# Forming Silu on scalar with its own table in place of vector's product with a Tanh, in the expert stage of a two-layer transformer kernel

## The chip, the cores and the metric

The kernel runs on one core of a Trainium2 chip. The metric is the time of one execution in microseconds, the median over several runs. A core has five engines with a queue each: TensorE (PE; its weight loads are PEld), vector (DVE), scalar (ACT), POOL (GpSimd) and SyncE (SP), which issues most DMAs. They wait for each other by semaphores alone.

## The reference, cut to what matters

Eight batches of 256 tokens with 128 features go through two layers: windowed attention, a quantised feed-forward network with a convolution and a Silu, a linear attention, and a mixture of 16 experts with a shared one. The change touches the last:

```python
g = jnp.einsum('nh,ehm->enm', x, w_gate)
u = jnp.einsum('nh,ehm->enm', x, w_up)
inter = jax.nn.silu(g) * u
y_e = jnp.einsum('enm,emh->enh', inter, w_down)
y = jnp.einsum('ne,enh->nh', combine, y_e)
shared = jnp.dot(jax.nn.silu(jnp.dot(x, sw_gate)) * jnp.dot(x, sw_up), sw_down)
return (y + shared).reshape(orig_shape)
```

`combine` holds each token's four normalised routing weights, times 2.5. Elsewhere the reference has softmax (an Exp), a sigmoid (formed from a Tanh) and the feed-forward Silu (formed from a Tanh too).

## The kernel before

Every engine runs its own program of nine iterations, t = 0 to 8. Iteration t works on three batches at once: the first attention of batch t (`stage1`), everything after it for batch t - 1 (`stage2`), and the projections and row scores of batch t + 1 (`nxt`). Iterations 2 to 6 are one hardware loop, the others are written out. Iteration 7 has no `nxt`, iteration 8 has only `stage2`, for batch 7. The order on each engine is the order of the calls, written by hand; `have(engine, name, b, k)` is a wait on the semaphore `name`.

TensorE's order in an iteration: turn the feed-forward input, parts of `mix` (L818), key scores in eight banks k (a mask matmul L711, then eight matmuls L714; bank k waits for the Exp of bank k - 2, `probs`), values (L733) and feed-forward work between them, the projection of queries and keys for the next batch (`qk_proj`, L670 and L671), the linear attention, the gate and up products of chunks 0 and 1, and then `experts`: eight row scores of the next batch (a mask matmul L686, then L691), with gate and up (L859, L860) of chunks 2 to 8, `turn_weights` (L867), `combine` (L879) and `down` (L891) between them. The first row score waits for `qk_rows`: the parts of queries and keys, which SyncE (L266, L271) and scalar (L478) spread over partitions by DMA after the projection.

Scalar's order in an iteration: casts for the feed-forward input (L492, L495, L498), four Identities (`ffn_mid`, L505), Exp of banks 0 and 1 (`exps`, L486), Tanh (L512), Exp of banks 2 and 3, Tanh, four more Exps, casts, the casts of queries and keys (L465), more casts, the logits' Tanh (L545), and then the experts' Tanh of chunks 0 to 8 (`experts`, L552) with the casts of routing weights (L568, L560).

The expert stage works in nine chunks of 128 hidden columns (eight with two experts each, chunk 8 the shared one), whose gate and up products lie beside each other in one of three PSUM banks (`R`, `RING` = 3). For each chunk scalar writes `gth = tanh(gate / 2)`, vector forms `ga = (gth + 1) * gate` (`gate`, L1336), which is twice the Silu, and then `inter = ga * up` (`gate_by_up`, L1342, or L1345 for chunk 8). The factor of two is taken back by 0.5 in the routing weights (`comb`) and in chunk 8. POOL multiplies chunks 0 to 7 by the routing weights (`weigh`, L416).

Vector computes those weights in `route`, a chain of 21 small steps, each of which waits for the one before. `between` puts other work of vector between its steps: the products of chunks 0 to 2 and, where there is a next batch, the first two row maxima (L1121). Chunks 3 to 8 follow behind `route`.

Of the kernel before, what the change touches and what calls it, by code (L numbers as in the profile page):

```python
# [17 lines left out]
ALU = mybir.AluOpType  # L18
ACT = mybir.ActivationFunctionType
AX = mybir.AxisListType  # L20

P = 128
B, S = 8, 256
# [16 lines left out]
EC = E * M1 // P  # L40
MC = EC + 1
# [24 lines left out]
         "g_ps": 1, "g_sb": 1, "p_ps": 4, "p_sb": 4, "u_slot": 1, "m_ps": 1, "m_sb": 1,  # L66
         "x3T_ps": 1, "x3T_sb": 1, "a_ps": 1, "x3": T, "x4T_ps": 1, "x4T_sb": 1,
         "lg_ps": 1, "lg_th": 1, "gate": 21, "cT_ps": 1, "cT_sb": 1,
         "gu_ps": MC, "cb_ps": EC // 2, "cb_sb": EC // 2, "g_th": MC, "m_a": MC, "m_b": MC, "m_c": EC, "y_ps": 1, "out_sb": 1}
for _p in ("l1", "l2", "l3", "l4"):  # L70
    COUNT.update({_p + "_st": T, _p + "_mv": T, _p + "_ve": 1, _p + "_rs": 1, _p + "_xn": T})

# [1 line left out]
def layers_kernel(nc, a, out):  # L74
    ctx = ExitStack()
    with ctx:
        def sb(name, shape, dt=F32):
            return ctx.enter_context(nc.sbuf_tensor(name, shape, dt))
# [110 lines left out]
        wsel, comb, cr1, cr2 = (sb(n, [P, T, E]) for n in ("wsel", "comb", "cr1", "cr2"))  # L189
        cparts = sb("cparts", [P, T, PARTS, 32], BF16)  # L190
        cT = sb("cT", [96, S], BF16)
        gth = sb("gth", [P, RING, S])
        ga = sb("ga", [P, RING, S])
        cbs = sb("cbs", [P, 4, S])
        inter = sb("inter", [P, MC, S])
# [259 lines left out]
        def _(act):  # L455
# [92 lines left out]
            def experts(b, c):  # L548
                have(act, "gu_ps", b, c)

                have(act, "m_a", b, c - RING) if c >= RING else have(act, "m_a", b - 1)
                nc.scalar.activation(gth[:, c % RING, :], R[c % RING][:, 0:S], ACT.Tanh, scale=0.5)\  # L552
                    .then_inc(sem["g_th"], 1)

            def weights(b, k):

# [519 lines left out]
        def _(dve):  # L1076
# [183 lines left out]
            def route(b, rows, quant):  # L1260

                n = [0]
                between = {6: lambda: gate(b, 0), 7: lambda: gate_by_up(b, 0),
                           9: lambda: gate(b, 1), 10: lambda: gate_by_up(b, 1), 12: lambda: quant is None or ffn_max(quant),
                           16: lambda: rows is None or row_max(rows, 0), 18: lambda: gate(b, 2),
                           19: lambda: rows is None or row_max(rows, 1), 20: lambda: gate_by_up(b, 2)}

                def link(ins, wait=True):  # L1270
                    ins.then_inc(sem["gate"], 1)
                    n[0] += 1
                    if n[0] in between:
                        between[n[0]]()
                    if wait and n[0] < COUNT["gate"]:
                        if n[0] in (6, 8, 11, 14):
                            dve.drain()
                        else:
                            have(dve, "gate", b, n[0] - 1)

                have(dve, "lg_th", b)
                link(v.scalar_tensor_tensor(out=sc[:, :, :], in0=lth[:, :, :], scalar=0.5,
                                            in1=gbh[:, None, :].broadcast_to([P, T, E]), op0=ALU.mult, op1=ALU.add))
                pairs = sc[:, :, :].rearrange("p t (g a b) -> p (t g) a b", g=GROUPS, b=2)
                link(v.tensor_tensor(pair_sum[:, :, :], pairs[:, :, :, 0], pairs[:, :, :, 1], ALU.add), False)
                link(v.tensor_tensor(pair_max[:, :, :], pairs[:, :, :, 0], pairs[:, :, :, 1], ALU.max))
                link(v.tensor_tensor(cross[:, :], pair_max[:, :, 0], pair_max[:, :, 1], ALU.add), False)
                link(v.tensor_tensor(same[:, :], pair_sum[:, :, 0], pair_sum[:, :, 1], ALU.max))
                link(v.tensor_tensor(gsum[:, :, 0:GROUPS], cross[:, :].rearrange("p (t g) -> p t g", t=T),
                                     same[:, :].rearrange("p (t g) -> p t g", t=T), ALU.max))  # L1290
                for t in range(T):
                    ins = v.max(gtop[:, t, :], gsum[:, t, :])
                link(ins)
                link(v.tensor_copy(repg[:, :, 0:TOPG], gtop[:, :, 0:TOPG]))
                for t in range(T):
                    ins = v.match_replace(gmark[:, t, :], repg[:, t, :], gsum[:, t, :], PICKED)
                link(ins)
                link(v.tensor_scalar(gsel[:, :, :], gmark[:, :, 0:GROUPS], PICKED, None, ALU.is_equal))
                for t in range(T):
                    ins = v.tensor_tensor(emask[:, t, 0:E].rearrange("p (g e) -> p g e", g=GROUPS),  # L1300
                                          sc[:, t, :].rearrange("p (g e) -> p g e", g=GROUPS),
                                          gsel[:, t, :, None].broadcast_to([P, GROUPS, EG]), ALU.mult)
                link(ins)
                for t in range(T):
                    ins = v.max(etop[:, t, :], emask[:, t, :])
                link(ins)
                link(v.tensor_copy(repe[:, :, 0:TOPK], etop[:, :, 0:TOPK]), False)
                link(v.tensor_reduce(tsum[:, :], etop[:, :, 0:TOPK], AX.X, ALU.add))
                link(v.tensor_scalar(trec[:, :], tsum[:, :], 1e-20, None, ALU.add), False)
                for t in range(T):  # L1310
                    ins = v.match_replace(emark[:, t, :], repe[:, t, :], emask[:, t, :], PICKED)
                link(ins)
                link(v.reciprocal(tnorm[:, :], trec[:, :]), False)
                link(v.scalar_tensor_tensor(out=wsel[:, :, :], in0=emark[:, :, 0:E], scalar=PICKED, in1=emask[:, :, 0:E],
                                            op0=ALU.is_equal, op1=ALU.mult))
                for t in range(T):
                    ins = v.tensor_scalar(comb[:, t, :], wsel[:, t, :], tnorm[:, t:t + 1], 0.5 * GSCALE,
                                          ALU.mult, ALU.mult)
                link(ins)
                have(dve, "cT_ps", b - 1)  # L1320
                link(v.tensor_copy(cparts[:, :, 0, 0:E], comb[:, :, :]))
                v.tensor_tensor(cr1[:, :, :], comb[:, :, :], cparts[:, :, 0, 0:E], ALU.subtract).then_inc(s_gate2, 1)
                dve.wait_ge(s_gate2, 3 * b + 1)
                v.tensor_copy(cparts[:, :, 1, 0:E], cr1[:, :, :]).then_inc(s_gate2, 1)
                dve.wait_ge(s_gate2, 3 * b + 2)
                v.tensor_tensor(cr2[:, :, :], cr1[:, :, :], cparts[:, :, 1, 0:E], ALU.subtract).then_inc(s_gate2, 1)
                dve.wait_ge(s_gate2, 3 * b + 3)
                link(v.tensor_copy(cparts[:, :, 2, 0:E], cr2[:, :, :]))
                assert n[0] == COUNT["gate"], n[0]

            def gate(b, c):

                have(dve, "g_th", b, c)
                if c == 0:
                    have(dve, "y_ps", b - 1)
                v.scalar_tensor_tensor(out=ga[:, c % RING, :], in0=gth[:, c % RING, :], scalar=1.0,  # L1336
                                       in1=R[c % RING][:, 0:S], op0=ALU.add, op1=ALU.mult).then_inc(sem["m_a"], 1)

            def gate_by_up(b, c):
                have(dve, "m_a", b, c)  # L1340
                if c < EC:
                    v.tensor_tensor(inter[:, c, :], ga[:, c % RING, :], R[c % RING][:, S:2 * S], ALU.mult)\  # L1342
                        .then_inc(sem["m_b"], 1)
                else:
                    v.scalar_tensor_tensor(out=inter[:, c, :], in0=ga[:, c % RING, :], scalar=0.5,  # L1345
                                           in1=R[c % RING][:, S:2 * S], op0=ALU.mult, op1=ALU.mult).then_inc(sem["m_b"], 1)

            def finish(b):
                have(dve, "y_ps", b)
# [113 lines left out]
            def iteration(t, stage1=True, stage2=True, nxt=True, second=False):  # L1463
# [41 lines left out]
                    norm_apply("l2", x1, t)  # L1505
                if stage2:
                    route(t - 1, t + 1 if nxt else None, t if stage1 else None)
                    gate(t - 1, 3)
                    gate(t - 1, 4)
                    for c in (3, 4):  # L1510
                        gate_by_up(t - 1, c)
                        if nxt:
                            row_max(t + 1, c - 1)
                    for c in range(AHEAD, MC):
                        gate(t - 1, c)
                        if nxt:
                            row_max(t + 1, c - 1)
                        gate_by_up(t - 1, c)
                        if stage1 and c == AHEAD:
                            ffn_quant(t)  # L1520
                else:
                    ffn_max(t)
                    ffn_quant(t)
                    setup_sum_rows()
                    for k in range(8):
                        row_max(t + 1, k)
# [74 lines left out]
```

## Time and profile before

| | |
|---|---|
| median of 3 runs | 491.95 us |
| the runs | 490.1, 491.95, 498.76 us |
| profiled execution, span from first to last instruction | 489.1 us |
| mean granted TensorE clock | 0.923 |
| busy: TensorE, its weight loads, vector, scalar, POOL | 404.5, 295.6, 335.6, 175.2, 115.7 us |

The profiled execution has no time of its own beside its span: what lies around the span can only be read from the runs, of which the fastest is 1.0 us longer and the median 2.9 us. Times in the rows are microseconds from the start of the span. Idle time of an engine matters only where another one waits for it.

### The profile page before, as it was taken

How to read it: one execution, taken by the hardware profiler on the slowest of the kernel's cores; microseconds unless marked ns; L12 is line 12 of the kernel's file. 1: busy time of each engine (PE TensorE's matmuls, PEld its weight loads, DVE VectorE, ACT ScalarE, POOL GpSimd, SP SyncE). 2: the span in 40 equal slices, each digit the busy share in tenths (PEclk: the TensorE clock that was granted, in tenths of full speed). 3: DMA queues.
4: the chain of work that ended last, by engine and by line, in shares of the span. 5: the costliest groups of instructions: out<-in, count | busy, mean ns of one | idle time of the engine just before them, and what ended most of it. 6: DMA issues, size and time to landing. Idle time of an engine off the chain costs nothing.

```text
span 489.1 us, 14112 instructions
## 1 busy us (share of the span) xinstructions
PE 404.5 (83%) x5356; PEld 295.6 (60%) x5356; DVE 335.6 (69%) x1122; ACT 175.2 (36%) x378; POOL 115.7 (24%) x182
## 2 busy tenths in 40 slices
PE   3277978996999699969998799959995999875567
PEld 2245724774787368736875487727873677564446
DVE  4844366777787678775887578757876686677454
ACT  1211430542454235432545146414542353333023
POOL 4600030131413231231215041504131310130104
PEclk9999997899999889997999799969998899989579
DMA  4640075015001500070005200340015000000000
GB/s 136 181 137 3 3 97 157 6 26 76 1 14 24 77 2 12 7 83 7 12 0 68 28 8 5 44 52 0 12 22 53 0 13 3 2 1 12 0 1 13
DMA packets 25251, 17.09 MB, mean 35 GB/s; under 512 B 2945, under 2 KB 23937, under 8 KB 25217
## 3 DMA queue, kind: packets, MB, share of 16 engines
q1 hardware_dynamic: 22176, 12.96, 15.6%
q10 hardware_dynamic: 3040, 3.67, 3.6%
q8 instruction: 22, 0.36, 0.3%
q14 instruction: 13, 0.10, 0.1%
HBM read 9.02 MB, written 1.05 MB: 21 GB/s over the span
## 4 chain that ended last, share of the span: by engine, by line
PE 50%; issue 14%; DMA 11%; DVE 10%; SPq 9%; ACT 2%; POOL 2%; DVEq 0%; POOLq 0%; ACTq 0%
DMA K<-parts_s 10%; PE F L891 6%; PE A L714 4%; PE M L859 4%; PE A L691 4%; PE A L711 3%; SPq L266 3%; SPq L271 3%; PE M L818 3%; PE O L733 3%; PE F L859 3%; PE A L686 3%; PE M L860 3%; PE F L860 2%; SPq L295 2%
## 5 line engine op out<-in xcount | busy, mean ns | idle before, releaser
L416 POOL TENSOR_TENSOR inter<-inter,cbs 128x256 f32<-128x256 f32 x64 | 44.8, 726 | 132.9 <-ACT cbs L560 119.2
L384 POOL TENSOR_TENSOR l_ve_s<-l_mv_s,eps 128x2 f32<-128x2 f32 x32 | 8.3, 259 | 209.5 <-DVE l_mv_s L1091 209.5
L686 PE MATMUL A<-mask_s,identb 128*128 128x384 bf16 x64 | 25.9, 404 | 32.2 <-DMA K<-parts_s 29.1
L486 ACT ACTIVATE PT<-A 128x512 f32<-128x512 f32 x64 | 37.3, 594 | 35.4 <-PE A L714 34.7
L1121 DVE TENSOR_REDUCE mx<-A 128x4 f32<-128x384 f32 x64 | 35.5, 555 | 19.6 <-PE A L691 19.2
L891 PE MATMUL F<-md_s,inter 128*128 128x128 f32 x288 | 42.9, 283 | 1.1 <-POOL inter L416 1.0
L891 PEld LDWEIGHTS F<-md_s,inter 128*128 128x128 f32 x288 | 37.5, 191 | 5.8 <-POOL inter L416 3.7
L818 PE MATMUL M<-PG,AT 128*128 128x128 f32 x256 | 37.0, 292 | 0.0
L859 PE MATMUL M<-x4T,mg_s 128*128 128x256 f32 x96 | 36.0, 461 | 0.4 <-DVE inter L1342 0.4
L1096 DVE TENSOR_SCALAR l_xn_s<-x_s,l_mv_s,l_rs_s 128x128 f32<-128x128 f32 x64 | 25.1, 432 | 16.1 <-POOL l_rs_s L387 16.0
L818 PEld LDWEIGHTS M<-PG,AT 128*128 128x128 f32 x256 | 33.6, 205 | 0.5
L552 ACT ACTIVATE gth<-M 128x256 f32<-128x256 f32 x48 | 18.4, 383 | 42.2 <-PE M L860 42.2
L809 PE MATMUL F<-BV,G 128*128 128x512 f32 x64 | 31.5, 596 | 1.1 <-ACT PG L528 0.6
L860 PE MATMUL M<-x4T,mu_s 128*128 128x256 f32 x96 | 31.8, 416 | 0.0
L686 PEld LDWEIGHTS A<-mask_s,identb 128*128 128x128 bf16 x64 | 6.9, 108 | 38.9 <-issue 29.6
L691 PEld LDWEIGHTS A<-K,Q 48*32 48x32 bf16 x1024 | 15.2, 103 | 23.1 <-issue 23.1
L552 ACT ACTIVATE gth<-F 128x256 f32<-128x256 f32 x24 | 9.3, 386 | 53.4 <-PE F L860 52.9
L1336 DVE SCALAR_TENSOR_TENSOR ga<-gth,M 128x256 f32<-128x256 f32 x48 | 19.9, 417 | 12.2 <-ACT gth L552 12.0
L714 PEld LDWEIGHTS A<-Q,K 50*128 50x128 bf16 x512 | 18.3, 95 | 15.6 <-issue 15.6
L691 PE MATMUL A<-K,Q 48*32 48x96 bf16 x1024 | 26.3, 231 | 0.0
L711 PE MATMUL A<-mask_t,identb 128*128 128x512 bf16 x64 | 24.8, 388 | 1.6 <-DMA Q<-nhl 1.6
L528 ACT ACTIVATE PG<-F 128x512 f32<-128x512 f32 x32 | 19.0, 597 | 19.4 <-PE F L809 19.4
(230 smaller groups left out, 890.2 us busy)
## 6 DMA issues: line engine op xcount, KB each, us to landing
Q<-parts_s SPq DMA_DIRECT2D x40, 64.0 KB
K<-parts_s SPq DMA_DIRECT2D x40, 64.0 KB
x_s<-in_x SPq DMA_DIRECT2D x8, 128.0 KB, 6.1
ctxT_s<-in_ctxT SPq DMA_DIRECT2D x8, 128.0 KB, 5.8
ctx_all<-in_ctxT SPq DMA_DIRECT2D x1, 1024.0 KB, 8.0
ctxn<-in_ctx SPq DMA_DIRECT2D x8, 128.0 KB, 5.7
out<-y SPq DMA_DIRECT2D x8, 128.0 KB, 1.9
mg_s<-in_mg SPq DMA_DIRECT2D x1, 576.0 KB, 7.2
```

The costliest lines, as they stand in the source:

```text
L416: pool.tensor_tensor(inter[:, c, :], inter[:, c, :], cbs[:, c % 4, :], ALU.mult)\
L486: nc.scalar.activation(PT[:, n % 2, 8 * (k % 2):8 * (k % 2) + 8, :].rearrange("p h q -> p (h q)"), A[k % 2][:, :], ACT.Exp).then_inc(sem[" ...
L686: pe.matmul(bank[:, 0:HG * KT], identb[:, :], mask_s[:, t:t + 1, :].broadcast_to([P, HG, KT]), start=True, stop=False, skip_group_check=True)
L691: tile = pe.matmul(bank[QT * j:QT * j + QT, KT * h:KT * h + KT], Q[0:ROWS, HG * hg + h, q0:q0 + QT], K[0:ROWS, HG * hg + h, q0:q0 + KT], s ...
L711: pe.matmul(bank[:, :], identb[:, :], mask_t[:, min(n, 1):min(n, 1) + 1, :].broadcast_to([P, 8, WIN]), start=True, stop=False, skip_group_ ...
L714: last = pe.matmul(bank[:, WIN * h:WIN * h + WIN], K[:, 8 * half + h, WIN * n:WIN * n + KEYS], Q[:, 8 * half + h, WIN * n:WIN * n + WIN], ...
L809: pe.matmul(F[1 - k % 2][:, :], G[:, :], BV[:, 4 * k:4 * k + 4, :], start=True, stop=True)\
L818: pe.matmul(MB[0][:, 0:P], AT[:, h, :], PG[:, h, :], start=(h == 0), stop=False)
L859: pe.matmul(bank[:, 0:S], mg[:, c, :], x4T[:, :], start=True, stop=True)
L860: pe.matmul(bank[:, S:2 * S], mu[:, c, :], x4T[:, :], start=True, stop=True)\
L891: last = pe.matmul(Y[:, P * t:P * t + P], inter[:, c, P * t:P * t + P], md[:, c, :], start=(c == 0 and t == 0), stop=(c == MC - 1), skip_g ...
L1121: v.tensor_reduce(mx[:, HG * hg:HG * hg + HG, t], A[(k + 1) % 2][:, 0:HG * KT] .rearrange("p (h c) -> p h c", c=KT), AX.X, ALU.max).then_i ...
```

## The change

Scalar applies Silu to the gate product and writes `ga` itself. Vector's `gate` and the tile `gth` are gone, and `gate_by_up` waits for scalar's Silu (`g_silu`). The factors of 0.5 in the routing weights and in chunk 8 go. Scalar's wait before it overwrites a slot of `ga` is now on `m_b` (the product with up) and no longer on `m_a` (the product that is gone). Exp and Silu are functions of different tables of scalar; Tanh was used beside Exp without another load. The loads aren't written in the kernel: they are placed when it is built, two in a batch.

```diff
-         ... "g_th": MC, "m_a": MC, "m_b": MC, ...
+         ... "g_silu": MC, "m_b": MC, ...
-        gth = sb("gth", [P, RING, S])
             def experts(b, c):
                 have(act, "gu_ps", b, c)
-                have(act, "m_a", b, c - RING) if c >= RING else have(act, "m_a", b - 1)
-                nc.scalar.activation(gth[:, c % RING, :], R[c % RING][:, 0:S], ACT.Tanh, scale=0.5)\
-                    .then_inc(sem["g_th"], 1)
+                have(act, "m_b", b, c - RING) if c >= RING else have(act, "m_b", b - 1)
+                nc.scalar.activation(ga[:, c % RING, :], R[c % RING][:, 0:S], ACT.Silu).then_inc(sem["g_silu"], 1)
...
-                between = {6: lambda: gate(b, 0), 7: lambda: gate_by_up(b, 0),
-                           9: lambda: gate(b, 1), 10: lambda: gate_by_up(b, 1), 12: lambda: quant is None or ffn_max(quant),
-                           16: lambda: rows is None or row_max(rows, 0), 18: lambda: gate(b, 2),
-                           19: lambda: rows is None or row_max(rows, 1), 20: lambda: gate_by_up(b, 2)}
+                between = {7: lambda: gate_by_up(b, 0), 10: lambda: gate_by_up(b, 1), 12: lambda: quant is None or ffn_max(quant),
+                           16: lambda: rows is None or row_max(rows, 0), 19: lambda: rows is None or row_max(rows, 1), 20: lambda: gate_by_up(b, 2)}
...
-                    ins = v.tensor_scalar(comb[:, t, :], wsel[:, t, :], tnorm[:, t:t + 1], 0.5 * GSCALE,
+                    ins = v.tensor_scalar(comb[:, t, :], wsel[:, t, :], tnorm[:, t:t + 1], GSCALE,
...
-            def gate(b, c):
-
-                have(dve, "g_th", b, c)
+            def gate_by_up(b, c):
+
+                have(dve, "g_silu", b, c)
                 if c == 0:
                     have(dve, "y_ps", b - 1)
-                v.scalar_tensor_tensor(out=ga[:, c % RING, :], in0=gth[:, c % RING, :], scalar=1.0,
-                                       in1=R[c % RING][:, 0:S], op0=ALU.add, op1=ALU.mult).then_inc(sem["m_a"], 1)
-
-            def gate_by_up(b, c):
-                have(dve, "m_a", b, c)
-                if c < EC:
-                    v.tensor_tensor(inter[:, c, :], ga[:, c % RING, :], R[c % RING][:, S:2 * S], ALU.mult)\
-                        .then_inc(sem["m_b"], 1)
-                else:
-                    v.scalar_tensor_tensor(out=inter[:, c, :], in0=ga[:, c % RING, :], scalar=0.5,
-                                           in1=R[c % RING][:, S:2 * S], op0=ALU.mult, op1=ALU.mult).then_inc(sem["m_b"], 1)
+                v.tensor_tensor(inter[:, c, :], ga[:, c % RING, :], R[c % RING][:, S:2 * S], ALU.mult)\
+                    .then_inc(sem["m_b"], 1)
...
                     route(t - 1, t + 1 if nxt else None, t if stage1 else None)
-                    gate(t - 1, 3)
-                    gate(t - 1, 4)
                     for c in (3, 4):
                         gate_by_up(t - 1, c)
                         if nxt:
                             row_max(t + 1, c - 1)
                     for c in range(AHEAD, MC):
-                        gate(t - 1, c)
+                        gate_by_up(t - 1, c)
                         if nxt:
                             row_max(t + 1, c - 1)
-                        gate_by_up(t - 1, c)
                         if stage1 and c == AHEAD:
                             ffn_quant(t)
```

## Rows read from the trace of the kernel before

**Rows 1.** The page, part 1: busy time and share of each engine.

```profile
PE 404.5 (83%) x5356; PEld 295.6 (60%) x5356; DVE 335.6 (69%) x1122; ACT 175.2 (36%) x378; POOL 115.7 (24%) x182
```

**Rows 2.** Chain of waits, iterations 4 and 5: start, duration, what.

```profile
263.48 8.65 DMA K<-parts_s
...
314.98 9.01 DMA K<-parts_s
```

**Rows 3.** Timeline, iteration 4: start, duration, engine, line, operation, [idle before].

```profile
272.25 0.50 PE L686 MATMUL A<-mask_s,identb 128*128 128x384 bf16 x1 [5.19 <-DMA K<-parts_s]
...
277.80 0.18 DVE L1328 CAST cparts<-cr 128x32 bf16<-128x32 f32 x1
...
279.44 0.31 PE L867 MATMUL M<-identb,cparts 128*96 128x128 bf16 x2
```

**Rows 4.** Busy time by stretch, with instructions (x) and granted clock.

```profile
273.00:303.00 30.00, 30.00 (x449) 22.56 (x437) 23.43 (x67) 13.28 (x28) 7.26 (x10) 0.93 0.02 5
431.00:434.00 3.00, 3.00 (x11) 2.27 (x12) 1.23 (x4) 0.69 (x2) 0.00 (x0) 0.50 0.00 0
477.00:480.00 3.00, 2.53 (x15) 1.84 (x15) 1.38 (x5) 1.74 (x4) 0.92 (x2) 1.00 0.00 0
```

The columns of rows 4 are the stretch, its length, the busy time of PE, PEld, DVE, ACT and POOL, the clock, the DMA share and GB/s.

**Rows 5.** Timeline, batch 6 in its expert stage (iteration 7), scalar, vector and TensorE.

```profile
423.13 0.19 ACT L545 ACTIVATE lth<-M 128x32 f32<-128x32 f32 x1
...
425.14 0.40 DVE L1342 TENSOR_TENSOR inter<-ga,M 128x256 f32<-128x256 f32 x1
...
426.24 0.42 DVE L1336 SCALAR_TENSOR_TENSOR ga<-gth,M 128x256 f32<-128x256 f32 x1
426.58 0.16 DVE L1298 TENSOR_SCALAR gsel<-gmark 128x8 f32<-128x8 f32 x1
...
430.96 0.45 PE L867 MATMUL M<-identb,cparts 128*96 128x128 bf16 x2 [2.66 <-DVE cparts L1328]
...
435.20 0.71 PE L891 MATMUL F<-md_s,inter 128*128 128x128 f32 x4 [0.21 <-POOL inter L416]
```

**Rows 6.** Timeline, batch 7 in its expert stage (iteration 8), the same three engines.

```profile
471.87 0.39 ACT L552 ACTIVATE gth<-M 128x256 f32<-128x256 f32 x1 [1.21 <-PE M L860]
...
472.29 0.42 DVE L1336 SCALAR_TENSOR_TENSOR ga<-gth,M 128x256 f32<-128x256 f32 x1
...
472.75 0.42 DVE L1342 TENSOR_TENSOR inter<-ga,M 128x256 f32<-128x256 f32 x1
...
476.86 0.31 PE L867 MATMUL M<-identb,cparts 128*96 128x128 bf16 x2 [2.43 <-DVE cparts L1328]
...
479.86 0.71 PE L891 MATMUL F<-md_s,inter 128*128 128x128 f32 x4 [0.47 <-POOL inter L416]
```

**Rows 7.** Groups by line: xcount, then busy us, mean ns, idle before.

```profile
L486 ACT ACTIVATE PT<-A 128x512 f32<-128x512 f32 x64 | 37.3, 594 | 35.4 <-PE A L714 34.7
L1336 DVE SCALAR_TENSOR_TENSOR ga<-gth,M 128x256 f32<-128x256 f32 x48 | 19.9, 417 | 12.2 <-ACT gth L552 12.0
```

**Rows 8.** Timeline, start of the Exps in iterations 2, 5 and 7, scalar and TensorE.

```profile
139.82 1.08 ACT L505 ACTIVATE hc<-hs,columns_s 128x256 f32<-128x256 f32 x2
...
140.80 1.05 ACT L486 ACTIVATE PT<-A 128x512 f32<-128x512 f32 x2
...
141.75 0.38 PE L711 MATMUL A<-mask_t,identb 128*128 128x512 bf16 x1
...
291.09 0.38 ACT L495 ACTIVATE q1T<-F 128x256 bf16<-128x256 bf16 x1 [2.20 <-PE F L750]
...
400.82 1.25 ACT L486 ACTIVATE PT<-A 128x512 f32<-128x512 f32 x2 [0.37 <-PE A L714]
...
402.36 0.38 PE L711 MATMUL A<-mask_t,identb 128*128 128x512 bf16 x1
```

**Rows 9.** Timeline of scalar at the program's start: the one table load.

```profile
1.83 1.28 ACT L579 ACT_TABLE_LOAD   x1 [1.83 <-issue]
7.83 0.20 ACT L579 ACTIVATE bqs<-columns_s 128x1 f32<-128x1 f32 x1 [4.71 <-DMA bo_s<-in_bo]
```

More of the change, by code:

```diff
@@ L68 @@
          "lg_ps": 1, "lg_th": 1, "gate": 21, "cT_ps": 1, "cT_sb": 1,
-         "gu_ps": MC, "cb_ps": EC // 2, "cb_sb": EC // 2, "g_th": MC, "m_a": MC, "m_b": MC, "m_c": EC, "y_ps": 1, "out_sb": 1}
+         "gu_ps": MC, "cb_ps": EC // 2, "cb_sb": EC // 2, "g_silu": MC, "m_b": MC, "m_c": EC, "y_ps": 1, "out_sb": 1}
 for _p in ("l1", "l2", "l3", "l4"):
```

## The prediction

> **What bounds the kernel now.** I read the busy shares first, then the chain of waits, then the timeline of one batch, engine by engine. TensorE is busy 83% of the span, vector 69%, scalar 36% [rows 1], but what counts is who waits for whom. The chain of waits repeats itself with each steady batch: TensorE's work in a row, then the projection of queries and keys, scalar's casts, SyncE's issues, the DMA that spreads keys over partitions, and TensorE again [rows 2]. One period is 51.5 us (from 263.48 to 314.98 in the DMA rows). TensorE sits idle 5.19 us before the first mask matmul of row scores, until that DMA lands [rows 3]; from there on it has no gap (busy for the whole 30 us from 273 to 303 [rows 4]). So inside a steady batch a microsecond counts only if it is added to TensorE's unbroken run; work taken from vector or scalar that TensorE doesn't wait for is worth nothing. The two last batches differ: batch 6 is routed with no row scores beside it, batch 7 with nothing beside it at all, and there TensorE waits 2.66 and 2.43 us for vector's routing weights [rows 5, 6].
>
> **Part 1, vector's gate product.** 72 products go (48 read one pair of banks, 24 the third), of about 417 ns, so 30.0 us of vector's busy time [rows 7]. The 72 Tanh of about 0.39 us become 72 Silu of the same shape [rows 6]; no row shows a Silu, so I take the Tanh's time for it (the bounds, 0.3 us less and 0.3 us more, lie in steady batches inside the slack below). The factor 0.5 that goes from the routing weights and from chunk 8 leaves one instruction in the place of another: 0 us.
>
> In steady batches none of the 30 us is on the path. Between the DMA's landing and the end of the expert stage TensorE waits neither for vector nor for POOL. The cover is TensorE's own work; vector's routing ends at 277.98 and TensorE comes to it at 279.44 [rows 3], 1.46 us later. Value taken: 0.
>
> In batch 6 the routing chain is on the path [rows 5]. The products of chunks 0, 1 and 2 stand in it. For chunk 1 the link after it starts 0.34 us after the product (426.24 to 426.58); chunk 2 has the same order, so both come off: 0.68 us, less if the links' own latency shows (bounds 0.3 to 0.8). Chunk 0 gives nothing, as the Silu has to wait for its table (part 3). In batch 7 [rows 6] chunk 0 no longer holds up the links behind it, and what ends last next is the Silu of chunk 1, there at 472.26 (471.87 + 0.39), where `gate_by_up` of chunk 1 now starts at 472.75: about 0.45 us gained at that point, and 0.34 us more at chunk 2: 0.79 us. The bounds are 0.4 and 1.2 us.
>
> A shorter wait may also save TensorE's clock. After the wait of 2.66 us in batch 6 the granted clock is 0.50 for 431 to 434 us; after the one of 2.43 us in batch 7 it is 1.00 [rows 4]. From the turn of the weights to the first `down` matmul it is 4.24 us in batch 6 (430.96 to 435.20) and 3.00 us in batch 7 (476.86 to 479.86) [rows 5, 6]. The wait in batch 6 becomes about 2.0 us, below the one that cost nothing, so I take a gain of 1.24 us; the other bound is 0.
>
> **Part 2, the table load ahead of Exp.** Today one load serves the whole program: 1283 ns [rows 9]. It also shows that a load goes ahead of what its activation waits for: it is done at 3.11 us and the activation starts at 7.83, when a DMA has landed. With Silu at the end of each batch, the first Exp of the next one needs its own table. Scalar's order there is four Identities, two Exps, Tanh, two Exps, Tanh. In iteration 2 the Identities end at 140.90, where the first Exp has already begun, at 140.80 [rows 8]: no idle time stands before it, so nothing hides the load. Its price is 1.28 us and the overlap of neighbours that it breaks (two Exps of 594 ns [rows 7] take 1.05 us together, so 0.14 us): 1.42 us. The first Exp now ends at 141.39. TensorE needs it for the third score bank, whose mask matmul starts at 141.75 [rows 8]; scalar's result reaches another engine in 0.03 us (472.26 to 472.29 [rows 6]), I allow 0.06, and the slack is 0.30 us. So TensorE's run grows by 1.12 us. Nothing takes it back later: I followed the seam on, and the second Tanh comes about 1.1 us later too, with vector's product done before TensorE's transposes; the projection and the DMA move along. The low bound is 1.28 - 0.30 = 0.98 us; the high one, if the load also lets scalar run empty for as long as 0.4 us, 1.5 us.
>
> Which batches pay it? Iterations 2 to 6 have the same seam (the first Exp straight behind the Identities, in all five): 5 x 1.12 = 5.6 us. In iteration 7, with no row scores ahead of it, scalar is idle 0.37 us before its Exp at 400.82 [rows 8]: load from 400.45 to 401.73, Exp done at 402.33, needed at 402.36, so 0 to 0.1 us; I take 0.1. Iteration 1 has had no Silu, and the last one has no Exp. If Tanh can't be had from Silu's table, the feed-forward Tanh of batch 7 pays a load as well, about 1 us. I take 0, with 1 us in the range.
>
> **Part 3, the table load ahead of Silu.** It stands between the logits' Tanh and the first Silu. In batch 6 Tanh ends at 423.32 [rows 5]: load to about 424.7, Silu done at 425.1, just when `gate_by_up` of chunk 0 starts now (425.14): 0 us. A steady batch has the same order and 1.46 us of slack behind it (above): hidden. Chunks 1 to 8 find their table loaded. Scalar's new wait, for `m_b` in place of `m_a`, has behind it scalar's casts of weights and then the experts' POOL products; but the matmul that it also waits for has waited for the same `m_b` already, so 0 us.
>
> **Sum.** Of the profiled execution, whose span is 489.1 us: 5.6 + 0.1 - 0.68 - 0.79 - 1.24 = + 3.0 us, so 492.1. Its span lies 1.0 us under the fastest run and 2.9 under the median; the median of 491.95 becomes 495.0. About 2%, or 9.8 us, is what a measurement of this kernel can tell from no change. With all bounds at one end the sum is 489.1 + 4.9 + 0 - 0.8 - 1.2 - 1.24 = 490.8, at the other 489.1 + 7.5 + 0.5 - 0.3 - 0.4 + 1 = 497.4; beside the median that is 493.7 to 500.3.
>
> **Rivals.**
> (a) A switch costs twice its record. Rows 9 can't exclude it: the activation behind the one load waited 4.7 us for a DMA. Then the seam costs 2.57 + 0.14 - 0.30 = 2.41 us. Five make 12.0; iteration 7 pays 1.3; in batch 6 the Silu comes 1.3 us late and takes 0.68 and the clock's gain away, + 0.6; batch 7 gives 0.79. Together + 13.1, so 502.2 in the profile and 505 beside the median: slower by 2.7%. It passes 9.8 us from about 1.9 us a seam on. For it: nothing in this trace shows an activation at work right behind a load. Against it: the record itself is 1.28 us. Chance 0.14. The Trainium skill ("ScalarE: Activation LUTs", section on what ACT_TABLE_LOAD costs) gives 1283 ns and a drain of about 1380 ns for each switch; by that rule the sum would be about 505, and the trace agrees with its first half alone, 1283 ns.
> (b) The load is placed where scalar idles, ahead of the copies that open a batch: scalar waits 2.20 us there [rows 8]. Then Part 2 is 0 and the sum is - 2.7: 489.3 beside the median. For it: the load of rows 9 ran ahead of its wait. Against it: copies and Identities ran under the present table without one of their own, so nothing needs the new one before Exp. Chance 0.10.
> (c) The change doesn't do what it says: a load more or fewer per batch (a Tanh that switches too). One more exposed in each of seven batches makes + 7, so 502. Chance 0.06.
> (d) Vector's relief is worth more, since the lists of waits hide late links in steady batches: 0.4 us in each of six gives -2.4, so 492.6, inside my range. Chance 0.05.
>
> **How the numbers follow.** My forecast has 0.65, its own range is 492.5 to 500. To hold the time 8 times in 10 the range takes in (b), (d) and an intermediate switch cost (1.8 us a seam, 3.4 us more, and its share of batch 6 give 500 to 502): 489 to 502. Slower by over 2%: (a) and a little of (c), 0.16; faster by over 2%, below 482: 0.02, as even (b) is far from it; within 2%: 0.82.
>
> **What would show it.** Right: loads of 1.28 us, 13 more of them; scalar without idle time before the load that precedes Exp; a new idle time of TensorE of about 1.1 us at the third mask matmul of L711 in iterations 2 to 6, released by scalar's PT; the period up from 51.5 to 52.6 us; the idle time before row scores still about 5 us by the DMA; TensorE's waits for routing weights in the last batches down to about 2.0 and 1.7 us, the first with no slow clock behind it. Wrong: gaps between load and Exp (rival a), loads behind `x1k` or ahead of the copies (rival b), a wait at another bank, or a period that shrinks. The key DMA is the one term that jitters by itself: 8.65 and 9.01 us in two neighbouring batches [rows 2].

## The result and the profile after

The changed kernel takes 504.18 us in the median of 4 runs (502.26 to 512.27), the kernel before 493.24 us (4 runs, 490.1 to 498.76); the ratio is 1.020, with an interval of 1.012 to 1.029. A second set of runs gave 1.017 (1.011 to 1.024) against a median of 494.55 us: on 494.6 us that is 8.6 us (5.6 to 11.7) more, where 3.0 us were forecast. Runs of one and the same program lie up to 16 us apart here, so the verdicts below rest on ratios with their intervals, and where the profiles are compared, on the stretches between fixed points of TensorE's order. The ratios leave out every run more than 1.5% above the fastest of its kernel.

The page of the changed kernel, parts 1 and 2 (busy time; the clock in 40 slices), answers to [rows 1]:

```profile
PE 405.6 (81%) x5356; PEld 296.6 (59%) x5356; DVE 316.0 (63%) x1050; ACT 191.1 (38%) x391; POOL 112.9 (23%) x182
...
PEclk9657999598899969997999899988999799989569
```

Vector has lost 19.6 us of busy time (72 instructions, not 30.0 us as forecast: the records of the lost products add up to 30.0 us, but they overlapped those of their neighbours). Scalar has gained 15.9 us, TensorE works as long as before (405.6 and 404.5 us); the span grew by 11.1 us. So TensorE waits more or runs more often at the lower of its two clock levels. The groups of scalar's instructions (lines, busy us, mean ns):

```profile
L551 ACT ACTIVATE ga<-M 128x256 f32<-128x256 f32 x48 | 17.6, 382 | 34.2 <-PE M L858 34.1
L551 ACT ACT_TABLE_LOAD x7 | 9.0, 1283 | 0.1
L485 ACT ACT_TABLE_LOAD x6 | 7.7, 1283 | 0.1
L577 ACT ACT_TABLE_LOAD x1 | 1.3, 1283 | 1.8 <-issue 1.8
```

Thirteen loads came in, seven ahead of Silu and six ahead of Exp, 1283 ns each, and a Silu lasts as long as the Tanh did. No load stands in the last iteration: its Tanh was served beside Silu. The load of L577 is the one of [rows 9]. The seam of iteration 4 is next, scalar and then TensorE (timeline), and answers to [rows 8]:

```profile
251.21 2.08 ACT L504 ACTIVATE hc<-hs,columns_s 128x256 f32<-128x256 f32 x4 [1.01 <-DVE hs L1181]
253.31 1.28 ACT L485 ACT_TABLE_LOAD   x1
254.60 1.08 ACT L485 ACTIVATE PT<-A 128x512 f32<-128x512 f32 x2
...
253.15 1.16 PE L816 MATMUL M<-PG,AT 128*128 128x128 f32 x8
255.26 0.39 PE L709 MATMUL A<-mask_t,identb 128*128 128x512 bf16 x1 [0.95 <-ACT PT L485]
```

The reader is to see three things. The load begins as the Identities end (251.21 + 2.08 = 253.29), with no idle time to hide it. The Exp begins 0.01 us after the load has ended, at 254.60, so a switch costs its record and no more. And TensorE's third mask matmul now waits 0.95 us for the Exp. The list of TensorE's waits (us in total, times, the longest) shows it as a group of five, beside its two waits for DMAs, which were 29.1 and 1.6 us in the kernel before:

```profile
PE A L684 <- DMA K<-parts_s: 31.0, 6, 5.6
...
PE A L709 <- DMA Q<-nhl: 6.0, 2, 4.6
PE A L709 <- ACT PT L485: 4.7, 5, 1.0
```

Of the 6.0 us, 4.6 stand in iteration 1; what they are is said below.

For a comparison that no clock disturbs I took the stretch from the first mask matmul of the key scores (L709) to the projection (L668). In iterations 2 to 6 it lasts 13.42 us in the kernel before, each time, and 14.54 us in the changed one, each time: 1.12 us, five times 5.6 us, as forecast. It lasts 14.54 us in the second trace of the changed kernel too. The other stretch of a batch, from the first row score to the key scores, is not as steady: 20.79 to 22.62 us for the row scores of iterations 1 to 5 in the kernel before and 21.15 to 22.65 us in the changed one.

The expert stage of batch 6 and of batch 7 answers to [rows 5] and [rows 6] (timeline, vector and TensorE):

```profile
436.17 1.28 ACT L551 ACT_TABLE_LOAD   x1
437.46 0.66 ACT L551 ACTIVATE ga<-M 128x256 f32<-128x256 f32 x2
...
436.40 0.19 DVE L1278 SCALAR_TENSOR_TENSOR sc<-lth,gbh 128x32 f32<-128x32 f32 x1
...
437.88 0.42 DVE L1332 TENSOR_TENSOR inter<-ga,M 128x256 f32<-128x256 f32 x1 [0.17 <-ACT ga L551]
...
443.01 0.31 PE L865 MATMUL M<-identb,cparts 128*96 128x128 bf16 x2 [2.45 <-DVE cparts L1324]
...
487.97 0.31 PE L865 MATMUL M<-identb,cparts 128*96 128x128 bf16 x2 [1.35 <-DVE cparts L1324]
```

From the first link of the routing chain to the turn of the weights it is 6.61 us in batch 6 (7.39 before, from 423.57 to 430.96) and 7.66 us in batch 7 (8.25 before, from 468.61 to 476.86). But the wait in batch 6 is still 2.45 us, since TensorE comes earlier too: its wait begins 4.16 us behind the first link, where it began 4.73 us behind it. Behind it the clock is low as it was (busy time and, third from the end, the clock):

```profile
444.00:446.00 2.00, 2.00 (x8) 1.43 (x7) 0.00 (x0) 0.52 (x2) 0.00 (x0) 0.50 0.01 4
448.00:451.00 3.00, 3.00 (x22) 2.80 (x21) 2.93 (x7) 1.82 (x4) 2.44 (x5) 1.00 0.00 0
```

A second trace of the same kernel (e2 below) has the same wait at the same place, and the full clock behind it (timeline, then busy time and clock):

```profile
442.52 0.31 PE L865 MATMUL M<-identb,cparts 128*96 128x128 bf16 x2 [2.45 <-DVE cparts L1324]
...
442.50:445.50 3.00, 2.54 (x14) 1.85 (x14) 0.72 (x3) 1.74 (x4) 0.75 (x2) 1.00 0.01 3
```

From the turn of the weights to the first `down` matmul it is 3.01 us there, and 4.05 us in the first trace (4.24 us in the kernel before).

One more difference stands where the change has done nothing yet. In iteration 1 key scores to projection takes 13.43 us before and 16.98 us after, with the same instructions and no new load yet. These are the stretches ahead of it and in it, first of the kernel before, then of the changed one:

```profile
76.70:89.90 13.20, 11.71 (x163) 8.04 (x164) 7.54 (x14) 2.84 (x6) 0.00 (x0) 0.61 0.23 79
89.90:103.30 13.40, 13.15 (x358) 9.78 (x358) 11.33 (x32) 6.59 (x12) 1.61 (x2) 1.00 0.01 3
```

```profile
76.80:90.20 13.40, 7.75 (x163) 5.22 (x163) 7.52 (x14) 2.85 (x6) 0.00 (x0) 0.93 0.24 84
90.20:107.20 17.00, 16.74 (x359) 12.04 (x359) 11.37 (x32) 6.59 (x12) 1.19 (x2) 0.75 0.01 3
```

Before, the low clock (0.61 on the mean) fell where a DMA was awaited anyway; after, it fell into the key scores. That is 3.6 us of the 11.1 us between the two profiles, while the wait for Q ahead of it is 0.6 us before and 4.6 us after.

### The profile page after: what moved, and what is told of

Read it like the earlier page. It is cut to its first block, busy times and chain, and to the rows that moved or that the text cites. A ratio compares the mean times of both kernels' runs of the same rounds, so it can differ in the third digit from the quotient of the medians.

```text
span 500.2 us, 14053 instructions
## 1 busy us (share of the span) xinstructions
PE 405.6 (81%) x5356; PEld 296.6 (59%) x5356; DVE 316.0 (63%) x1050; ACT 191.1 (38%) x391; POOL 112.9 (23%) x182
## 4 chain that ended last, share of the span: by engine, by line
PE 52%; DMA 12%; issue 12%; DVE 9%; SPq 9%; ACT 4%; POOL 1%; DVEq 0%; ACTq 0%; POOLq 0%
DMA K<-parts_s 10%; PE F L889 6%; PE M L857 4%; PE A L689 4%; PE A L712 4%; PE A L709 4%; PE O L731 3%; SPq L265 3%; SPq L270 3%; PE F L857 3%; PE M L858 3%; PE A L684 3%; PE F L858 2%; SPq L294 2%; PE F L772 1%
## 5 line engine op out<-in xcount | busy, mean ns | idle before, releaser
L383 POOL TENSOR_TENSOR l_ve_s<-l_mv_s,eps 128x2 f32<-128x2 f32 x32 | 6.6, 206 | 229.2 <-DVE l_mv_s L1089 229.2
L709 PE MATMUL A<-mask_t,identb 128*128 128x512 bf16 x64 | 25.9, 405 | 10.8 <-DMA Q<-nhl 6.0
L551 ACT ACTIVATE ga<-M 128x256 f32<-128x256 f32 x48 | 17.6, 382 | 34.2 <-PE M L858 34.1
L551 ACT ACTIVATE ga<-F 128x256 f32<-128x256 f32 x24 | 9.3, 386 | 56.1 <-PE F L858 56.1
L1332 DVE TENSOR_TENSOR inter<-ga,M 128x256 f32<-128x256 f32 x48 | 19.8, 418 | 12.0 <-ACT ga L551 11.8
L712 PE MATMUL A<-Q,K 50*128 50x64 bf16 x512 | 26.6, 194 | 0.0
```

The source lines that it names most:

```text
L709: pe.matmul(bank[:, :], identb[:, :], mask_t[:, min(n, 1):min(n, 1) + 1, :].broadcast_to([P, 8, WIN]), start=True, stop=False, skip_group_ ...
L712: last = pe.matmul(bank[:, WIN * h:WIN * h + WIN], K[:, 8 * half + h, WIN * n:WIN * n + KEYS], Q[:, 8 * half + h, WIN * n:WIN * n + WIN], ...
```

## The experiments

**e1, e2: both kernels again.**

> The kernel before, unchanged, as a second look. Iteration 1 differs between the two traces by 3.8 us although nothing in it up to the expert stage was changed. Theory A (the change costs 1.12 us at each of five seams, and the rest of the 11 us is TensorE's slow stretches and DMAs falling elsewhere by chance): another trace of the same program differs from the first by several us in single iterations, in iteration 1 above all (44.2 us from projection to projection in the first trace, 48.0 in the changed kernel's), and the span may be up to 497. Theory B (the change itself costs all 11 us): the periods repeat within 0.5 us and the span is 488 to 491.

> The changed kernel, unchanged. Theory A: the ratio to the kernel before comes out at 1.006 to 1.015 with enough rounds, and in the trace the seams again cost 1.12 us each while other periods move. Theory B: 1.02 or more again, and the same periods as in the first trace of it (48.0, 52.0, 54.3, 52.9, 53.7, 52.2 us).

Measured: 0.999 (0.994 to 1.004) and 1.017 (1.011 to 1.024). The second trace of the kernel before has a span of 496.9 us, 7.8 more than the first; iteration 1 took 15.82 us from key scores to projection, where the first trace had 13.43, while iterations 2 to 6 repeated their 13.42 us. In the second trace of the changed kernel iteration 1 took 13.43 us. So iteration 1 is chance, as theory A says. But the ratio stayed at 1.017: its interval, 1.011 to 1.024, takes in only the upper end of theory A's 1.006 to 1.015, so something beside the seams seems to belong to the change. Theory B's other sign, the same periods again, did not come either.

**e3: the loads alone.**

```diff
                     logits(t - 1)
+                    if stage1:
+                        nc.scalar.activation(switch[:, 0:1], mhalf[:, 0:1], ACT.Silu)
                     experts(t - 1, 0)
```

> The kernel before with the two table loads alone: a Silu of 128x1 on scalar ahead of the experts' Tanh, nothing taken from vector. Theory A: + 5.7 us (five seams), ratio 1.010 to 1.015, with TensorE idle 0.95 us at the third mask matmul of the key scores in iterations 2 to 6. Theory B with the loads as the cause: + 10 us or more, 1.02. Theory C (vector's part of the change is what costs): 1.00 to 1.01.

Measured: 1.019 (1.013 to 1.024), 9.2 us (6.6 to 11.7). The stretch of key scores is 14.54 us in all five iterations. The loads alone cost what the whole change costs: theory C is out. Again it is more than 5.6 us.

**e4: the load for Exp brought forward.**

```diff
                 nc.scalar.activation(x1k[:, :, :], x1[:, :, :], ACT.Copy).then_inc(sem["x1_kept"], 1)
+                if early:
+                    nc.scalar.activation(switch[:, 1:2], mhalf[:, 0:1], ACT.Exp)
```

> The changed kernel with an Exp of 128x1 on scalar right behind the copy that opens an iteration, so that the load for Exp falls into scalar's 2.2 us of idle time there. Theory A: the 0.95 us of idle time at the third mask matmul is gone in iterations 2 to 6, the kernel is 5.6 us faster than the changed one and level with the kernel before or up to 2 us under it, ratio 0.995 to 1.002. Theory B, with anything but the exposed loads as the cause: 1.01 or more.

Measured: 1.002 (0.997 to 1.006). Scalar and TensorE at the seam (timeline):

```profile
236.81 1.28 ACT L494 ACT_TABLE_LOAD   x1
238.10 0.20 ACT L494 ACTIVATE switch<-mhalf 128x1 f32<-128x1 f32 x1
238.97 0.38 ACT L497 ACTIVATE q1T<-F 128x256 bf16<-128x256 bf16 x1 [0.67 <-PE F L751]
...
242.85 1.05 ACT L486 ACTIVATE PT<-A 128x512 f32<-128x512 f32 x2
...
243.80 0.38 PE L712 MATMUL A<-mask_t,identb 128*128 128x512 bf16 x1
```

The load and the small Exp take 1.49 of the 2.2 us that scalar idles there, the mask matmul waits for nothing, and key scores to projection is 13.42 us again. The load's place is the cause of the loss, not the load.

**e5, e6: the relief alone, and the loads alone but hidden.** e5 is the changed kernel with one word exchanged; it leaves out the Silu of the experts.

```diff
-                nc.scalar.activation(ga[:, c % RING, :], R[c % RING][:, 0:S], ACT.Silu).then_inc(sem["g_silu"], 1)
+                nc.scalar.activation(ga[:, c % RING, :], R[c % RING][:, 0:S], ACT.Tanh).then_inc(sem["g_silu"], 1)
```

> The changed kernel with Tanh in the place of Silu: it leaves out the Silu of the experts, whose gate becomes its Tanh, so no table load but the first is left and only vector's relief remains. Theory A (exposed loads cost, relief pays 2.5 us in the two last iterations alone): from the first key score of iteration 7 to the end 85.5 to 86.5 us in place of 87 to 89, and otherwise the periods of the kernel before; ratio 0.990 to 1.000. Theory C (taking work from vector makes the steady batches longer by a shifted DMA or clock): ratio 1.005 or more and TensorE's time from row scores to key scores longer than 21.7 us on the mean.

e6 joins the edits of e3 and e4 to the kernel before.

> The kernel before with both loads, the one for Exp brought forward into scalar's idle time behind the opening copy, and nothing taken from vector. Theory A: a load costs only where it is exposed, so no idle time at the third mask matmul, 13.42 us from key scores to projection, ratio 0.997 to 1.004. Theory D (a switch costs by itself, wherever it stands): 1.01 or more.

Measured: e5 1.001 (0.997 to 1.006), e6 0.999 (0.995 to 1.004). A hidden switch is free (theory D is out for it), and 20 us less busy time of vector buy nothing that the runs can tell. In the traces so far the relief does show at the end: from the first key score of iteration 7 to the last instruction of TensorE it is 84.8, 84.5, 84.6 and 85.3 us in the four with the relief (e4, e5 and both traces of the changed kernel) and 86.3, 88.5, 87.5 and 86.6 us in the four without (both of the kernel before, e3, e6): 2.4 us on the mean. One sign of theory C did come in e5: its row scores take 22.6 us on the mean, above the 21.7 us named; but its ratio is not the 1.005 or more that the theory asks for, though the interval reaches 1.006.

**e7: two more switches at the seam.**

```diff
                 if stage1:
+                    if stage2 and not (isinstance(t, int) and t == 1):
+                        nc.scalar.activation(switch[:, 0:1], mhalf[:, 0:1], ACT.Exp)
+                        nc.scalar.activation(switch[:, 1:2], mhalf[:, 0:1], ACT.Silu)
                     exps(t, 0, 2)
```

> The changed kernel with two more switches at the seam (an Exp and a Silu of 128x1 ahead of the first Exp): three loads in a row in iterations 2 to 7. Theory A: each load adds 1.28 us and each small activation some 0.2 us, about 3 us more for each of five seams (4.1 us of idle time at the third mask matmul), less the part that is exposed in iteration 7, so 15 to 18 us over the changed kernel: ratio 1.048 to 1.056. If the slow stretches of TensorE's clock grow with the idle time at the seam, more: 1.06 to 1.08.

Measured: 1.058 (1.051 to 1.064), just above the first expectation of 1.048 to 1.056; the interval reaches into that one and into the second, 1.06 to 1.08. The seam in TensorE's timeline:

```profile
207.16 0.61 PE L713 MATMUL A<-mask_t,identb 128*128 128x512 bf16 x1 [3.96 <-ACT PT L486]
207.69 0.60 PE L716 MATMUL A<-Q,K 50*128 50x64 bf16 x8
208.23 0.61 PE L713 MATMUL A<-mask_t,identb 128*128 128x512 bf16 x1
```

Each load adds its 1.28 us, but behind a wait of 3.96 us the matmuls take 0.60 and 0.61 us where they take 0.39 and 0.40 us in the profile of the changed kernel: the granted clock is 0.50 there (206.0 to 208.5 us). Key scores to projection is 19.43 to 19.47 us in four of the five iterations, 2.1 us more than the wait alone explains, and 21.86 us in iteration 2.

**e9, e10: a plain delay in the load's place.** A first form of it with an f32 tile (e8) gave no result: the tile needs 5120 bytes where 2592 are left. Like e7, on the kernel before, with one Copy in place of the two activations (for e10 half of it):

```diff
+                        nc.scalar.activation(idle[:, :, :], AT[:, 0:10, :], ACT.Copy)
```

> The kernel before with a Copy of 128x1280 (to bf16) on scalar where the changed kernel has its load for Exp, about 1.25 us by the durations of shorter ones, and no new table load. Theory A (a load costs what its time costs at this place): 1.0 us of idle time at the third mask matmul in iterations 2 to 6, + 5 us by that alone, and the same surplus in TensorE's slow stretches as the loads-only kernel has, ratio 1.012 to 1.019. Theory D (a switch costs by itself): 1.010 or less, clearly under the 1.0186 of the loads alone.

> The same with a Copy of 128x640, about 0.72 us. The seam itself would cost 0.4 to 0.5 us in each of five iterations, + 2.2 us. Theory A with a surplus that goes by the idle time at the seam: 3.5 us in all, ratio 1.007. If the surplus comes from where the slow stretches of TensorE's clock fall in the batch, and not from the idle time, it needn't follow the size: anywhere from 1.003 to 1.012, with the mean time from row scores to key scores above the 21.7 us of the kernel before where the ratio is high.

Measured: e9 1.011 (1.006 to 1.017), 5.4 us; e10 1.008 (1.002 to 1.015), 4.2 us. The seams are 0.85 us (14.27 or 14.28 us from key scores to projection) and 0.32 us, so 4.3 and 1.6 us in five iterations. What a load costs at this place is of the size that any work of its length costs there. But e9 lies between what theory A (1.012 to 1.019) and theory D (1.010 or less) expected, its interval takes in both and overlaps that of e3 (1.013 to 1.024), so these runs can't say whether the exposed switch costs more than a delay of its length.

**e11 to e14: TensorE's idle time ahead of the row scores filled.** The profiles show the kernel's largest wait, 5 us a batch, with the low clock behind it. The edit, on the kernel of e4 (e11, and e14 again), on the kernel before (e12) and on the changed kernel (e13):

```diff
-                scores(0)
                 gate_up(b, 2)
-                scores(1)
                 gate_up(b, 3)
-                scores(2)
                 gate_up(b, 4)
+                scores(0)
+                scores(1)
+                scores(2)
                 scores(3)
...
-                           16: lambda: rows is None or row_max(rows, 0), ... 19: lambda: rows is None or row_max(rows, 1), ...
...
                     route(t - 1, t + 1 if nxt else None, t if stage1 else None)
+                    if nxt:
+                        row_max(t + 1, 0)
+                        row_max(t + 1, 1)
```

> The changed kernel with the early Exp, and TensorE's 5 us of idle time before row scores filled: gate and up of chunks 2, 3 and 4 ahead of the first row score, and vector's first two row maxima behind the routing chain. 2.6 us of TensorE's work moves into idle time in each of six iterations, and the routing chain ends before the row scores, so 10 to 16 us less than the kernel before, ratio 0.965 to 0.98. If the row scores then wait for the row maxima (the third for the first one), 2 to 3 us are given back in each iteration and the ratio is 0.99 to 1.0.

> The kernel before with the same filling of TensorE's idle time, and its Tanh and vector's products kept. If vector's relief is worth something once TensorE's idle time is filled, this is 1 to 3 us slower than the early Exp with the filling; if it is worth something in the last two iterations alone, 2.5 us slower. Ratio 0.97 to 0.985.

> The changed kernel with TensorE's idle time ahead of row scores filled, but without the early Exp: its load stays exposed. Theory A (five seams of 1.12 us are the cost, the surplus is where the slow stretches fall): 5.6 us slower than the same kernel with the early Exp, and less surplus, as the slow stretches are shorter here: 5 to 7 us, ratio 0.963 to 0.968 beside 0.953. Theory D (an exposed load costs 8 to 9 us by itself): 0.970 or more.

> The filled kernel with the early Exp again, on the same chip as the one without it: ratio 0.950 to 0.956, and in the trace 13.42 us from key scores to projection against 14.54.

Measured: e11 0.953 (0.947 to 0.958) and, again (e14), 0.955 (0.949 to 0.962); e12 0.966 (0.961 to 0.971); e13 0.977 (0.971 to 0.983). The kernel of e11 takes 473.7 us and beats both kernels of this case; e11 and e12 gained more than expected (0.965 to 0.98 and 0.97 to 0.985), e13 less. TensorE's timeline ahead of the row scores in e11:

```profile
266.81 0.70 PE L860 MATMUL M<-x4T,mg_s 128*128 128x256 f32 x2
267.34 0.59 PE L861 MATMUL M<-x4T,mu_s 128*128 128x256 f32 x2
270.32 0.33 PE L687 MATMUL A<-mask_s,identb 128*128 128x384 bf16 x1 [2.38 <-DMA K<-parts_s]
```

The wait is 2.4 us where it was 5.2 [rows 3]. Here Silu on scalar, with its load hidden, is worth more than in the kernel it was made for: e12 has the filling with the old product, and lies 5 us above e11 (479.04 and 473.7 us). Why is not shown. TensorE now waits for vector's product with up in e12 thirteen times, and not once in e11 (waits of TensorE, e12):

```profile
PE A L686 <- DMA K<-parts_s: 9.9, 6, 2.4
PE M L859 <- DVE inter L1342: 4.2, 13, 0.4
```

But twelve of these waits stand ahead of TensorE's wait for the keys, two in each iteration, and that wait is shorter for it: 9.9 us in all, against 12.0 us in e11 and 11.4 us in e14.

e13 against e11 and e14 asks once more what the exposed load costs: 0.977 against 0.953 and 0.955, about 11 us (6 to 15 by the intervals of e13 and e14), against 5 to 7 us expected. Key scores to projection is 14.54 us against 13.42 us, so 5.6 us of it are the seams again. For the rest the row scores are a candidate. The 19 us from the first row score on in iterations 2 to 5, first with the exposed load (e13), then without (e14):

```profile
172.20:191.20 19.00, 19.00 (x224) 14.52 (x225) 11.37 (x28) 5.66 (x13) 5.66 (x8) 0.82 0.03 8
222.60:241.60 19.00, 18.84 (x221) 14.36 (x222) 10.80 (x28) 5.28 (x13) 5.59 (x8) 0.82 0.01 2
274.20:293.20 19.00, 18.86 (x222) 14.35 (x223) 10.99 (x26) 5.43 (x13) 5.65 (x8) 0.82 0.01 3
325.80:344.80 19.00, 18.97 (x224) 14.45 (x225) 10.96 (x26) 5.58 (x13) 5.73 (x8) 0.82 0.02 6
```

```profile
171.20:190.20 19.00, 18.88 (x237) 14.38 (x238) 12.35 (x32) 8.30 (x18) 5.75 (x8) 0.91 0.04 11
219.70:238.70 19.00, 18.84 (x235) 14.52 (x235) 12.20 (x30) 8.22 (x18) 5.55 (x8) 0.91 0.03 9
268.10:287.10 19.00, 18.84 (x221) 14.43 (x222) 10.61 (x27) 6.77 (x15) 5.59 (x8) 0.82 0.01 2
317.80:336.80 19.00, 18.88 (x252) 14.76 (x252) 14.01 (x34) 9.72 (x21) 5.55 (x8) 1.00 0.03 9
```

TensorE is busy in all of them; the clock is 0.82 four times with the exposed load, and 0.91, 0.91, 0.82 and 1.00 without. From row scores to key scores the six batches take 116.8 us in e13 and 114.8 and 112.8 us in e11 and e14: 2.0 and 4.0 us. But these are single traces: e11 and e14 are one program and lie 2.0 us apart, and e12, which has no exposed load, takes 115.9 us. So this doesn't show that the exposed load makes the row scores slower. Another 2.9 us between e13 and e14 lie in iteration 1 (17.84 and 14.92 us from key scores to projection), where no new load stands yet.

**e15: a load and a delay.** The kernel of e3 with the Copy of e9 as well.

> The loads-only kernel with a Copy of 128x1280 behind the load for Exp as well: 1.12 + 1.1 to 1.3 us at the seam, 11 to 12 us in five iterations. If the surplus of the exposed load is in proportion to the idle time it makes, 17 to 18 us, ratio 1.035. If it is a matter of where the slow stretches fall with that length of batch, 11 to 14 us, ratio 1.022 to 1.028.

Measured: 1.058 (1.052 to 1.063), 28 us, far from both. The wait at the seam is 2.10 us, which by itself adds 2.3 us to the stretch, 11 us in five iterations. TensorE's timeline behind it, and the clock from the first key score of iteration 3 to its projection:

```profile
199.29 0.61 PE L717 MATMUL A<-mask_t,identb 128*128 128x512 bf16 x1 [2.10 <-ACT PT L488]
199.82 0.60 PE L720 MATMUL A<-Q,K 50*128 50x64 bf16 x8
...
205.46 1.97 PE L780 MATMUL F<-ident,hc 128*128 128x128 f32 x8
```

```profile
194.70:214.50 19.80, 17.45 (x360) 12.64 (x358) 11.60 (x31) 10.38 (x17) 0.89 (x2) 0.74 0.00 1
```

The same stretch of iteration 2, with the same wait:

```profile
140.70:156.40 15.70, 13.36 (x361) 9.77 (x358) 11.47 (x31) 10.21 (x17) 0.89 (x2) 1.00 0.02 4
```

The granted clock is 0.74 in iteration 3, and the stretch takes 19.8 us where it takes 13.4; in iteration 2 the clock stays at 1.00 and the stretch takes 15.7 us. The five iterations take 92.4 us against 67.1: 25 of the 28 us. So the price of idle time at this seam isn't its length alone: 0.95 us costs about its length in this stretch (1.12 us), 2.10 us costs its length once in five, and 1.4 to 4.2 us more of slow clock behind it in the other four.

## Why the prediction was wrong

The forecast was 495.0 us with a range up to 502.0; 504.18 us were measured. By its own steps:

- **What bounds the kernel**: right. TensorE's order decides, and relief of vector in steady batches bought nothing that can be measured (e5). The relief itself was 19.6 us of busy time and not 30.0, which changes nothing in the sum, as in steady batches none of it was on the path.
- **Part 2, the load ahead of Exp**: right in its mechanism, its place and its size: 1.12 us in each of iterations 2 to 6, 14.54 against 13.42 us, in both traces of the changed kernel, in e3 and in e13; nothing in iteration 7. As for rival (a), the Trainium skill ("ScalarE: Activation LUTs", section on what ACT_TABLE_LOAD costs) adds a drain of about 1380 ns to each switch. The trace doesn't show it: the Exp begins 0.01 us behind its load, and a hidden switch cost nothing (e6). Here the measurement decides. Rival (a)'s 505 us lies near the result for another reason.
- **Part 3, the load ahead of Silu**: right. Silu lasts as long as Tanh, and the product of chunk 0 in batch 6 comes 1.48 us behind the first link, as against 1.57 us.
- **Part 1, the last two batches**: the routing chains became 0.78 and 0.59 us shorter; 0.68 and 0.79 were forecast. The clock gain of 1.24 us in batch 6 failed as a forecast. I had read it from one wait of 2.66 us with low clock behind it and one of 2.43 us without. The wait became 2.45 us and not 2.0, as TensorE comes earlier too, and behind 2.45 us the clock was low in the first trace of the changed kernel and full in the second; in e6 it was full behind 2.67 us. So the length of a wait in this neighbourhood doesn't decide. The end as a whole came near the forecast, 2.4 us shorter on the mean of four traces against four, where the terms give 2.7; in the filled kernels it doesn't repeat (86.3 us in e12 without the relief; 85.3, 86.5 and 86.6 us in e11, e13 and e14 with it). It isn't where the miss lies.
- **Sum**: this is the step that failed. It added the seams to a batch whose other stretches were taken as fixed, and so put at nothing, without a reason, any cost of the loads outside the seams. The loads cost 9.2 us by themselves (6.6 to 11.7, e3) and about 11 us in the filled kernel (e13), where five seams make 5.6 us; the whole change cost 8.6 us (5.6 to 11.7) where seams and end together made about 3. What this surplus is stays open. The row scores may hold a part: from row scores to key scores the six batches take 132.8 and 134.5 us in the changed kernel and 135.5 us in e3, and 131.4, 132.1, 132.1 and 131.4 us in both traces of the kernel before, e4 and e6; but e5, which has no exposed load, takes 135.7 us, and e7 and e15, with the largest idle times at the seam, 131.6 and 132.1 us. From the projection to the first row score there is no difference (98.9 to 101.7 us in six batches with the exposed load, 98.2 to 101.0 us without). Key scores to projection of iteration 1, which stands before any new load, takes 13.4 to 17.0 us in the traces with it and 13.4 to 15.8 us in those without. That slow stretches fall elsewhere when a batch gets longer is a guess that no run here tests by itself; more profiles of each kernel would be needed.
- **The base**: three runs gave a median of 491.95 us, to which I added 3.0. With more runs it was 493.2 to 495.5 us, so 1.3 to 3.6 us of the 9.2 us between 495.0 and 504.18 lie there. I had named the jitter of the key DMA, and not that of the clock, which moved iteration 1 alone by 3.6 us.
- **The range**: it ended at 1.8 us a seam and had no term for a cost that isn't at the seam.

## What to carry to other kernels

Count a new table load by what scalar's neighbours are doing where it falls, and pull it with a tiny activation of the new function into idle time: the same thirteen loads cost 9 us (e3), or nothing (e6). When TensorE is the bound, a new wait in its order can cost more than its length, since the clock behind it may go down (e7, e15), so a sum of waits needs a wider upper bound than their lengths give. Work taken from an engine that nobody waits for may pay once the order of the awaited engine has changed: with its load hidden, Silu on scalar was worth nothing measurable before the reordering (e4) and 5 us after it (e11 against e12).

## What the runs showed of the hardware

- A table load takes 1283 ns and the next activation begins 0.01 us behind it (254.60 in the changed kernel). It is issued ahead of what its activation waits for (done at 3.11 us, activation at 7.83 us [rows 9]).
- Silu and Tanh of 128x256 from PSUM take the same 0.38 us. Silu's table served Tanh too: the last iteration has Tanh and Silu and no load.
- Behind an idle time of TensorE of 0.95 us, between busy stretches, the granted clock stayed at 1.00 (2.4 GHz) in all of the 20 seams of the changed kernel's two traces, e3 and e13; behind 3.96 us it fell to 0.50 (1.2 GHz), and behind 2.10 us it did in four of five seams of e15. Behind a wait of 2.45 us in batch 6 it was low in one trace of the changed kernel and full in the other, and behind 2.43 us in [rows 6] it didn't fall.
- One and the same program ran in 488.0 to 504.4 us; the stretch of TensorE that I compared, by contrast, repeats within 0.02 us wherever the clock is full.
